# Rotary rotation by sine products straight from PSUM, softmax's differences and sums on ScalarE, and a new sharing of the weights' low parts

### What does this kernel compute?

```python
x = x + jnp.tanh(g_xattn[0]) * attn_ref(_layernorm(x), ctx_4096, ctx_4096, pos, mask, Wq, Wk, Wv, Wo)
x = x + jnp.tanh(g_ffn[0]) * _L0_ffn_ref(_layernorm(x, axis=-1), L0_ffn_kernel)

def attn_ref(query, key, value, position_ids, src_mask, Wq, Wk, Wv, Wo):   # H 32 heads, KVH 8, D 128, E 512
    q = (query @ Wq).reshape(nb, q_len, H, D).transpose(0, 2, 1, 3)
    k = (key @ Wk).reshape(nb, q_len, KVH, D).transpose(0, 2, 1, 3)
    v = (value @ Wv).reshape(nb, q_len, KVH, D).transpose(0, 2, 1, 3)
    q = q * cos + _rotate_half(q) * sin          # _rotate_half(x) = concatenate([-x2, x1])
    k = k * cos + _rotate_half(k) * sin
    k, v = repeat(k, 4), repeat(v, 4)
    scores = where(mask == 0, -1e9, q k^T / sqrt(D))
    attn = softmax(scores)
    return (attn v) @ Wo
```

### What does the change do?

Before, ScalarE copied each half of a projection's PSUM bank to the other half of the partitions in SBUF, GpSimd multiplied that with the sine table, VectorE multiplied the bank with the cosine table, and GpSimd added both. After, VectorE multiplies each half of the bank with the sine half and writes to the other half of the partitions, then multiplies with the cosine; GpSimd only adds. The scale of the scores moves from the exponential to the query's tables, the maxima are subtracted as ScalarE's bias, and its accumulator sums the exponentials, in eight calls of 64 columns. GpSimd makes all low parts of the output weights but the last step's, and those of the later key weights, half of the value weights and one query chunk. The key projection of step 1 moves ahead of the first result on TensorE.

In both, `LATER = {1: ("V", 1), 3: ("K", 3)}` names the later key and value weights of a step, and `UNIT_OF_STEP = {1: 4, 2: 5, 3: 6, 4: 7}` the key or value projection in it (a key projection in steps 1 and 4).

```diff
-POOL_RESULTS = (0, *range(KV - 4, KV - 1))
-POOL_SECOND = tuple(range(1, KV - 4))
...
-            def sin_k(u):
-                pool.wait_ge(k_table_ok, 1)
-                pool.wait_ge(k_swapped, u + 1)
-                sw = k_swap[:, :].rearrange("p (h t) -> p h t", h=KU)
-                nc.gpsimd.tensor_tensor(sw, sw, across(sin_k_t, KU), ALU.mult).then_inc(k_sin_ok, 1)
-
             def sum_k(u):
-                pool.wait_ge(k_sin_ok, u + 1)
                 pool.wait_ge(k_cos_ok, u + 1)
                 need(pool, score_done, KU * (u - 1))
-                nc.gpsimd.tensor_tensor(k_rot[:, u % 2].rearrange("p h t -> p (h t)"), k_cos[:, :], k_swap[:, :],
+                nc.gpsimd.tensor_tensor(k_rot[:, u % 2].rearrange("p h t -> p (h t)"), k_cos[:, :], k_sin[:, :],
                                         ALU.add).then_inc(k_ok, 1)
-
-            def sin_q(g, p):
-                pool.wait_ge(q_table_ok, 1)
-                pool.wait_ge(q_swapped, PAIRS * g + p + 1)
-                sw = q_swap[:, p, :].rearrange("p (h t) -> p h t", h=2)
-                nc.gpsimd.tensor_tensor(sw, sw, across(sin_q_t, 2), ALU.mult).then_inc(q_sin_ok, 1)
             def sum_q(g, p):
                 n = PAIRS * g + p + 1
-                pool.wait_ge(q_sin_ok, n)
                 pool.wait_ge(q_cos_ok, n)
...
-
-            def low_results(g, first=0):
-
-                parts, before = by_chunk("O", g)
-                for j, (raw, hi, lo) in list(enumerate(parts))[first:]:
-                    pool.wait_ge(w_hi_ok["O"], before + j + 1)
-
-                    need(pool, w_lo_ok["O"], before + j)
-                    nc.gpsimd.tensor_tensor(lo, raw, hi.bitcast(F32), ALU.subtract).then_inc(w_lo_ok["O"], 1)
-
-            sin_k(0)
+                                        by_head(q_sin[:, p, :]), ALU.add).then_inc(q_ok, 1)
+
+            def low(kind, i, j):
+
+                parts, before = by_chunk(kind, i)
+                raw, hi, lo = parts[j]
+                pool.wait_ge(w_hi_ok[kind], before + j + 1)
+
+                need(pool, w_lo_ok[kind], before + j)
+                nc.gpsimd.tensor_tensor(lo, raw, hi.bitcast(F32), ALU.subtract).then_inc(w_lo_ok[kind], 1)
+
+            low("V", 0, 1)
             sum_k(0)
-            for p in range(PAIRS):
-                sin_q(0, p)
-                sum_q(0, p)
-            for p in range(PAIRS):
-                sin_q(1, p)
-                sum_q(1, p)
-            sin_k(1)
+            sum_q(0, 0)
+            sum_q(0, 1)
+            low("K", 1, 0)
+            low("K", 1, 1)
+            sum_q(1, 0)
+            low("Q", 2, 1)
+            sum_q(1, 1)
+            low("K", 2, 0)
+            low("K", 2, 1)
             sum_k(1)
-            low_results(0)
+            low("O", 0, 0)
+            low("O", 0, 1)
             for g in range(1, KV - 1):
-                sin_q(g + 1, 0)
                 sum_q(g + 1, 0)
-                sin_q(g + 1, 1)
                 sum_q(g + 1, 1)
                 if UNITS[UNIT_OF_STEP.get(g, 1)][0] == "K":
-                    sin_k(UNITS[UNIT_OF_STEP[g]][1])
                     sum_k(UNITS[UNIT_OF_STEP[g]][1])
-                if g in POOL_RESULTS:
-                    low_results(g)
-                if g in POOL_SECOND:
-                    low_results(g, 1)
+                low("O", g, 0)
+                if LATER.get(g, "-")[0] == "K":
+                    low(*LATER[g], 0)
+                low("O", g, 1)
+                if g in LATER:
+                    low(*LATER[g], 1)
...
-            def swap(to, what):
-
-                h = D // 2
-                copy(to[0:h, :], what[h:D, :])
-                return copy(to[h:D, :], what[0:h, :])
-
-            def swap_q(g, p):
-                n = PAIRS * g + p + 1
-                act.wait_ge(q_done, n)
-                need(act, q_ok, n - PAIRS)
-                swap(q_swap[:, p, :], q_b[p][:, :]).then_inc(q_swapped, 1)
-
-            def empty_unit(j):
-
-                kind, u = UNITS[j][0:2]
-                if kind == "K":
-                    act.wait_ge(k_done, u + 1)
-                    need(act, k_ok, u)
-                    swap(k_swap[:, :], kv_b[:, :]).then_inc(k_swapped, 1)
-                else:
-                    t = UNITS[j][2]
-                    act.wait_ge(v_done, TILES * u + t + 1)
-                    copy(v_hi[u][t], v_from(u, t)).then_inc(v_hi_ok, 1)
+            def high_values(u, t):
+                act.wait_ge(v_done, TILES * u + t + 1)
+                copy(v_hi[u][t], v_from(u, t)).then_inc(v_hi_ok, 1)
             def exponentials(g):
-                act.wait_ge(sub_ok, g + 1)
-                nc.scalar.activation(probs[:, :], probs[:, :], ACT.Exp, scale=SCALE).then_inc(exp_ok, 1)
+                act.wait_ge(max_ok, g + 1)
+                for n in range(PAIRS * NB):
+                    keys = slice(n * SEQ, (n + 1) * SEQ)
+                    ins = nc.scalar.activation(probs[:, keys], probs[:, keys], ACT.Exp, bias=soft[:, 0, n:n + 1],
+                                               accum_out=soft[:, 1, n:n + 1])
+                ins.then_inc(exp_ok, 1)
...
             tables(cos_k_t, sin_k_t, st_b, k_table_ok)
-            empty_unit(0)
             act.wait_ge(rows_q_t, 1)
             tables(cos_q_t, sin_q_t, res_b[0], q_table_ok)
-            swap_q(0, 0)
-            swap_q(0, 1)
             high("Q", 1, 0)
             high("Q", 1, 1)
-            empty_unit(1)
-            empty_unit(2)
+            high_values(0, 0)
+            high_values(0, 1)
             high_keys(1)
             act.wait_ge(gates_in, 16)
             nc.scalar.activation(gates[:, 2:4], gates[:, 0:2], ACT.Tanh).then_inc(gate_ok, 1)
-            swap_q(1, 0)
             high("Q", 2, 0)
             exponentials(0)
-            swap_q(1, 1)
             high("Q", 2, 1)
-            empty_unit(3)
             empty_turned(0)
             high_keys(2)
-            high_o(0)
             high("O", 0, 0)
             high("O", 0, 1)
+            high_o(0)
             for g in range(1, KV):
+                exponentials(g)
+                if g == KV - 1:
+
+                    nc.scalar.activation(warm_out[:, :], warm[:, :], ACT.Sqrt)
                 if g + 2 < KV:
                     high("Q", g + 2, 0)
-                exponentials(g)
-                if g == KV - 1:
-
-                    nc.scalar.activation(warm_out[:, :], warm[:, :], ACT.Sqrt)
-                if g + 1 < KV:
-                    swap_q(g + 1, 0)
-                if g + 2 < KV:
                     high("Q", g + 2, 1)
-                if g + 1 < KV:
-                    swap_q(g + 1, 1)
                 empty_turned(g)
                 if g == FFN_STEP:
@@ -519,8 +476,8 @@
                 if g in LATER:
                     for j in range(2):
                         high(*LATER[g], j)
-                if g in UNIT_OF_STEP:
-                    empty_unit(UNIT_OF_STEP[g])
+                if UNITS[UNIT_OF_STEP.get(g, 0)][0] == "V":
+                    high_values(*UNITS[UNIT_OF_STEP[g]][1:])
                 high("O", g, 1)
                 high_o(g)
...
                 if g > 1:
                     project_q(g + 1, 0)
                 project_q(g + 1, 1)
+                if g == 1:
+                    project_unit(UNIT_OF_STEP[g])
                 result(g - 1, 0, range(0, 2))
                 turn_probs(g)
                 result(g - 1, 0, range(2, GROUP))
                 if g in UNIT_OF_STEP:
-                    project_unit(UNIT_OF_STEP[g])
+                    if g > 1:
+                        project_unit(UNIT_OF_STEP[g])
                     attend(g)
...
-            def cos_k(u):
+            def rotate(cos_to, sin_to, bank, cos_t, sin_t, ok):
+
+                halves = (slice(0, D // 2), slice(D // 2, D))
+
+                def by_head(a):
+                    return a.rearrange("p (h t) -> p h t", h=2)
+
+                def both(table_t, own):
+                    return table_t[own, :].unsqueeze(1).broadcast_to([D // 2, 2, TOK])
+
+                for own, other in (halves, halves[::-1]):
+                    nc.vector.tensor_tensor(by_head(sin_to[own, :]), by_head(bank[other, :]), both(sin_t, other), ALU.mult)
+                nc.vector.tensor_tensor(by_head(cos_to), by_head(bank), across(cos_t, 2), ALU.mult).then_inc(ok, 1)
+
+            def rotate_k(u):
                 dve.wait_ge(k_table_ok, 1)
-
-                dve.wait_ge(k_swapped, u + 1)
+                dve.wait_ge(k_done, u + 1)
                 need(dve, k_ok, u)
-                nc.vector.tensor_tensor(k_cos[:, :].rearrange("p (h t) -> p h t", h=KU),
-                                        kv_b[:, :].rearrange("p (h t) -> p h t", h=KU), across(cos_k_t, KU),
-                                        ALU.mult).then_inc(k_cos_ok, 1)
-
-            def cos_q(g, p):
+                rotate(k_cos[:, :], k_sin[:, :], kv_b[:, :], cos_k_t, sin_k_t, k_cos_ok)
+
+            def rotate_q(g, p):
```

(113 more changed lines are left out.)

### Where does the old version spend its time?

How to read it: one execution, slowest core, us unless ns; L and a number is a source line. 1 busy time by engine, 2 the same in 40 slices (tenths; PEclk the granted TensorE clock), 3 DMA queues, 4 the chain that set the end, 5 groups by cost and what they waited for, 6 DMA issues and landing times.

```text
span 176.6 us, 2742 instructions; the slowest of 8 cores (173.8 to 176.6 us)
## 1 busy us (share of the span) xinstructions
PE 159.6 (90%) x1043; PEld 141.0 (80%) x1043; DVE 122.5 (69%) x174; ACT 95.5 (54%) x147; POOL 94.2 (53%) x62
## 2 busy tenths in 40 slices
PE   6799994997992999999999999999689999989991
PEld 6599882997981889987998799889578988867880
DVE  0494928969998596984498949619993851976274
ACT  3555499468479565664267626654845456173010
POOL 1510059639969719396429633949979497600000
PEclk9999999699999699999999999999969999999999
DMA  6899990392096419605151585061050000000003
GB/s 138 217 304 343 285 342 22 100 289 91 2 295 224 197 56 327 212 15 228 15 223 19 223 271 204 0 197 45 19 219 4 2 0 0 0 4 2 0 0 119
DMA packets 4861, 23.18 MB, mean 131 GB/s; under 512 B 816, under 2 KB 1328, under 8 KB 2672
## 3 DMA queue, kind: packets, MB, share of 16 engines
q1 hardware_dynamic: 4608, 22.74, 39.2%
q0 software_dynamic: 96, 0.26, 0.6%
q10 hardware_dynamic: 144, 0.00, 0.0%
HBM read 22.48 MB, written 0.52 MB: 130 GB/s over the span
## 4 chain that ended last, share of the span: by engine, by line
PE 71%; DVE 16%; ACT 7%; DMA 2%; issue 2%; DVEq 0%; SPq 0%; ACTq 0%
PE bank L541 19%; PE bank L542 18%; PE bank L543 17%; PE bank L638 7%; DVE wq_lo L853 4%; PE bank L666 4%; DVE probs L902 3%; DMA x_sb<-in_head 2%; PE bank L648 2%; ACT q_swap L371 2%; ACT wq_hi L371 1%; DVE probs L894 1%; DVE soft L900 1%; PE bank L547 1%; DVE probs L910 1%
## 5 line engine op out<-in xcount | busy, mean ns | idle before, releaser
L541 PE MATMUL bank<-xt_hi,wq_lo 128*128 128x256 f32 x124 | 36.4, 294 | 3.6 <-DVE wq_lo L853 3.6
L318 POOL TENSOR_TENSOR q_swap<-q_swap,sin_q_t 128x512 f32<-128x512 f32 x16 | 25.1, 1567 | 19.6 <-ACT q_swap L371 19.6
L542 PE MATMUL bank<-xt_lo,wq_hi 128*128 128x256 f32 x124 | 35.5, 286 | 0.0
L543 PE MATMUL bank<-xt_hi,wq_hi 128*128 128x256 f32 x124 | 35.3, 285 | 0.0
L541 PE MATMUL bank<-wo_hi,o_lo 128*128 128x512 f32 x64 | 27.6, 431 | 3.7 <-DVE o_lo L915 3.7
L340 POOL TENSOR_TENSOR wo_lo<-stage,wo_hi 128x1024 fp32r<-128x1024 f32 x11 | 26.8, 2441 | 6.8 <-ACT wo_hi L371 6.3
L330 POOL TENSOR_TENSOR q_rot<-q_cos,q_swap 128x512 f32<-128x512 f32 x16 | 27.5, 1718 | 4.5 <-DVE q_cos L886 2.0
L853 DVE TENSOR_TENSOR wq_lo<-stage,wq_hi 128x1024 fp32r<-128x1024 f32 (+1 forms) x18 | 28.1, 1577 | 0.3 <-ACT wq_hi L371 0.3
L541 PEld LDWEIGHTS bank<-xt_hi,wq_lo 128*128 128x128 f32 x124 | 24.3, 196 | 4.2 <-issue 4.2
L542 PE MATMUL bank<-wo_lo,o_hi 128*128 128x512 f32 x64 | 26.5, 414 | 0.0
L543 PE MATMUL bank<-wo_hi,o_hi 128*128 128x512 f32 x64 | 26.4, 413 | 0.0
(11 more groups left out here) (137 smaller groups left out, 300.5 us busy)
## 6 DMA issues: line engine op xcount, KB each, us to landing
stage<-in_wo SPq DMA_DIRECT2D x8, 1024.0 KB, 5.9
stage<-in_wq SPq DMA_DIRECT2D x6, 1024.0 KB, 6.1
stage<-in_head SPq DMA_DIRECT2D x2, 1024.0 KB, 15.1
stage<-in_head SPq DMA_DIRECT2D x3, 512.0 KB, 8.8
stage<-in_wk SPq DMA_DIRECT2D x3, 512.0 KB, 6.1
stage<-in_wv SPq DMA_DIRECT2D x1, 1024.0 KB, 5.5
x_sb<-in_head SPq DMA_DIRECT2D x2, 256.0 KB, 3.8
ctx_sb<-in_head SPq DMA_DIRECT2D x1, 512.0 KB, 7.6
```

Source lines behind the costliest of these rows:

```text
L318: nc.gpsimd.tensor_tensor(sw, sw, across(sin_q_t, 2), ALU.mult).then_inc(q_sin_ok, 1)
L541: nc.tensor.matmul(to, a_lo, b_hi, start=start, stop=False)
L542: nc.tensor.matmul(to, a_hi, b_lo, start=False, stop=False)
L543: return nc.tensor.matmul(to, a_hi, b_hi, start=False, stop=stop)
```

### What were the times without the change?

| | before |
|---|---|
| time, median of 3 (lowest to highest) | 178.31 us (177.69 to 188.19) |
| profiled execution's own time | 178.43 us |
| its span on the slowest core (all cores) | 176.6 us (173.8 to 176.6) |
| granted TensorE clock, the eight cores | 0.961 to 0.98 |
| TensorE matmul busy | 159.6 us (90%) |
| VectorE busy | 122.5 us (69%) |
| ScalarE busy | 95.5 us (54%) |
| GpSimd busy | 94.2 us (53%) |
| chain that ended last | TensorE 71%, VectorE 16%, ScalarE 7% |

### Faster or slower?

New time over old: 0.9946, so faster.

The changed kernel takes 176.87 us (median of 20 runs; before 178.01 us). The ratio is 0.9946, with a 95% interval of 0.9925 to 0.9967: faster by half a per cent, about 1 us, where 6 us were forecast.

What follows compares the result with a forecast made beforehand. TensorE was taken to bound the kernel, so only its waits could be won: 2.5 + 2 - 1 + 1 + 1 + 1 = 6.5 us, rounded down to 6, giving 172.5 us, range 168 to 178.

Steps and rivals of the forecast that it cites:

- 2 us gained in step 1: Step 1: output's low part right after the maxima, a key projection filling time, attention about 12.5 us after scores: 2 us gained.
- 1 us in step 5: Step 5 of the kernel: a gain of 1 us, given without further detail.
- 1 us of clock: Whole kernel: fewer idle stretches of TensorE give perhaps 1 us through the clock.
- The start: Kernel start: query weights for head group 1 come 1.4 us earlier, group 2's one more; 2.5 us gained together.
- Steps 2 and 3: Attention began 11.8 us after the scores' end before, so these steps lose 0.5 us each.
- Step 7: Step 7 of the kernel: a gain of 1 us, given without further detail.
- A sine product over 64 partitions: Each rotation on VectorE: half the partitions but as many columns, so 0.69 us each; three products 2.07 us against 0.69.
- the softmax chain: Softmax in each step: no longer than before, as two passes go and no weight chunk stands inside it.
- a rival that would make the kernel slower: Exponentials 0.5 us each, GpSimd low parts slow VectorE's; attention waits 1.5 to 2 us in seven steps; 184 us; slower 0.10.
- The exponentials: Softmax on ScalarE: eight calls of 64 columns at 0.26 us each, 2.1 us against 0.63 before.

### Why was the prediction wrong?

**The main cause.** The change removed waits of TensorE of about 10.0 us and put about 8.6 us of new ones in their place. The two sine products of every rotation lengthen VectorE's list in each step, so that the low part of the probabilities is ready 12 to 13 us after the scores in steps 1, 2 and 5, and attention waits for it: 7.0 us on the slowest core, 4.0 us of it in step 1. Behind these waits TensorE works for a while at less than its full clock, on core 0 at 0.66 and then 0.77 over 12 us of step 1, on the slowest core at 0.50 over 6 us of steps 5 and 6. With four of the sine products left out, all in step 1, the kernel took 171.41 us; with four left out in step 3 it took 176.79 us, as the changed kernel. So 2.8 us of VectorE's time in step 1 cost 5.4 us of the end. On the slowest core 2.9 us of that came before attention in step 1, 1.5 us behind it, where the clock had been low, and 0.8 us in step 2. Without any query sines the kernel took 164.25 us, 13.7 us less by the ratios to before, and the clock fell in none of its steps. That is 14.6 us under the kernel before, and the sines take nearly all of it back.

**The step that failed: 2 us gained in step 1, 1 us in step 5 and 1 us of clock.** The mechanism was named (attention will wait for the low probabilities behind two rotations and a weight chunk), and the time until attention was near: forecast about 12.5 us after the scores, measured 12.8 to 13.4 us on the eight cores, against 14.3 to 15.4 us before. What was wrong is to count a gain there. The new wait of 4.0 us is no shorter than the old one of 3.7 us, and it comes right before attention, so that the low clock behind it falls on attention and the results, for about twice as long on core 0 as before. There the stretch from attention to the next scores grew from 3.8 to 6.5 us, and step 1 lost 1.7 us instead of gaining 2. On the slowest core it grew from 3.8 to 5.3 us, and step 1 took 20.3 us against 20.2 us. The 1 us of clock didn't come either: the eight cores were granted 0.961 to 0.977, against 0.961 to 0.98 before. The Trainium skill says in "TensorE: Matmul & The Clock Gate", section "What's actually happening", that the slow clock is the default and that activity releases it. By that rule a wait can cost again after it has ended; the trace of step 1 on core 0 agrees, with the granted clock at 0.66 in the window that holds the wait and the first matmuls behind it.

**The cores part in step 5.** Forecast was a gain of 1 us. On core 0 step 5 gained 1.3 us, but not by the wait: TensorE waited 1.9 us for the low probabilities and 0.3 us for the probabilities, where it had waited 2.1 us before. What went is the low clock of before (0.72 over 6 us), so the forecast's number came there by luck. On core 3 six microseconds behind the same wait ran at a clock of 0.50, and steps 5 and 6 together took 2.8 us more than on core 0. Core 0's span fell by 2.7 us (174.5 to 171.8), the slowest span by 1.6 us (176.6 to 175.0), the time by about 1 us. Why the same wait is followed by the low clock on some cores and not on others stays open.

**The other terms.** The start was forecast at 2.5 us and gave 2.1 us on core 0 (end of the first scores at 32.6 instead of 34.7 us), 1.0 to 3.9 us on the eight cores. Steps 2 and 3, forecast at a loss of 1 us together, lost nothing on core 0; on the slowest core step 2 lost 1.1 us. Step 6 had no term and lost 0.4 us on core 0 and 1.3 us on the slowest. Step 7 gave the forecast 1 us. A sine product over 64 partitions took 688 ns, as estimated.

**GpSimd's passes were missed in the softmax chain.** The forecast held that the softmax chain, from the scores to the normalised probabilities, gets no longer. The normalising product rose from 786 to 1223 ns in the mean. In step 1 of core 0 it took 2.64 us and ended 0.54 us after the low part that GpSimd was making, and the chain took 7.2 us instead of 5.9 us. With half of GpSimd's low parts of the output weights left out the product took 0.69 us there, attention came 1.9 us earlier, and the kernel took 171.84 us. That GpSimd's low parts slow VectorE stood in the forecast only as a rival that would make the kernel slower. The Trainium skill states in "SBUF — State Buffer", section "Who interferes with whom", that a VectorE instruction with two SBUF inputs contends with a GpSimd instruction that reads SBUF. The trace agrees: this product slows, while the sine product, which reads one side from PSUM, took 683 to 694 ns every time.

**The exponentials.** The estimate was 0.26 us each and 2.1 us together. Measured were 338 ns each and 2.8 us from the start of the first to the end of the last accumulator read, so this term was too small by 0.7 us. The Trainium skill gives in "ScalarE: Activation LUTs", section "What ACT_TABLE_LOAD costs", 280 ns plus 0.833 ns a column for a call whose bias is a per-partition operand. The estimate from that page is 333 ns for 64 columns, and the row's 338 ns agrees. In the sum they weren't the cause: with the old softmax put back, TensorE waited 8.1 us for the probabilities and their low part, against 7.4 us, though the wait in step 1 fell from 4.0 to 2.2 us; how the time compares wasn't resolved. Another order didn't help either: with the low probabilities made two tasks earlier the wait moved whole to the next scores (7.7 us for the rotated queries) and the kernel took 180.93 us.

### What carries over to other kernels?

Add up a helper engine's list between two fixed points of the bounding engine, step by step, rather than over the span: here VectorE was 70% busy in the whole, and the same 2.8 us of its work cost 5.4 us in one step and nothing in another. If two late tasks of that list both feed the bounding engine, reordering may only move the wait, as it did here; then the list must get shorter, by less work or by fewer passes beside another engine that slows them. And price a wait of the matmul engine with the slow clock that may follow, and look at every core, for the slowest one sets the time.

### What did the runs show of the hardware?

- A wait of TensorE of 4.0 us in step 1 was followed on core 0 by a granted clock of 0.66 and 0.77 in two windows of 6 us; the matmul work from attention to the next scores took 6.5 us instead of 3.8 us. On core 3 the same wait was followed by 0.77 and 0.94, and that work took 5.3 us.
- A wait of 1.9 us in step 5 was followed by 6 us at 0.50 on core 3 and by no fall on core 0, in the same execution.
- A VectorE product over 128x512 with both inputs in SBUF took 0.69 us alone and 2.64 us when it started 0.3 us after a GpSimd low part of 2.42 us; it ended 0.54 us after that pass. Started as one such pass ended and ahead of the next, it took 0.77 us. Products that read one input from PSUM stayed at 683 to 694 ns.
- Each accumulating exponential over 64 columns leaves an accumulator read of 188 ns behind it, partly overlapped: a new call starts every 0.33 to 0.35 us, 2.8 us for eight.
